# 168 extra turns of the identity on TensorE ahead of and inside the first maxima fill

## The chip, the cores and the metric

The kernel runs on one NeuronCore of a Trainium2 chip. The metric is the device time of one execution in microseconds, a median of three runs. The profile is one execution taken by the hardware profiler; its span runs from the first to the last instruction that it records, and its own time is a little longer than its span.

## The reference

One transformer block on `x` of 4 x 1024 tokens by 128 features, in float32. The attention has 16 heads of 8 features; the feed-forward part quantizes its operands to FP4 in blocks of 16.

```
mod = silu(c) @ wmod                       # six rows per batch
h   = layernorm(x) * (1 + ca) + sa
q, k, v = h @ Wq.T, h @ Wk.T + bk, h @ Wv.T
attn = softmax(q k.T / sqrt(8)) v          # per head
x   = x + ga * (attn @ Wo.T + bo)
h   = layernorm(x) * (1 + cb) + sb
x   = x + gb * fp4_ffn(h)                  # gate, up, silu, down
```

## The kernel before

The 4096 tokens are cut into 8 chunks of 512 queries, the 16 heads into 4 groups of 4. One chunk and one group make a step (32 steps); a step walks over 8 key tiles of 128 keys. Every engine has its own program, written out by hand, and runs it strictly in the order of the code; semaphores join the engines.

The softmax needs a row maximum ahead of the exponentials. TensorE computes scores twice. First `mx` (L468) multiplies queries by keys with 62 of the 128 rows of the array for 128 queries of one head: two matmuls of 512 keys into one of two double banks `mx_ps`, and VectorE takes the maximum over the 1024 keys (`mx_read`, L1241, one reduce into `nm`). Such a pair of matmuls and its reduce are a unit, numbered from 0; here reduce 5 is the reduce of unit 5. A bank of `mx_ps` is written again when the reduce of two units earlier has ended (`mxfree`). Then `scores` (L505) computes keys by queries with the maxima as extra rows, into the three `ring` banks; ScalarE exponentiates them (L917, into `prob`), and `weighted` (L412) sums them against the values into `o_ps`.

The maxima run `LEAD` = 12 key tiles ahead of the scores, two units for each key tile. So before the first step, units 0 to 23 run by themselves: this is the maxima fill, with nothing else on TensorE but one turn. The 16 maxima of the first step are split by VectorE behind reduce 15 (`m_split`, L1248 and L1250), turned by TensorE behind unit 18 (`m_turn`), copied by ScalarE and written by four DMAs of SyncE into `qop` (L335); the first `scores` waits for these. From step 0 on TensorE issues a score, half a unit, a score, half a unit and so on, with the weighted sums of the key tile before behind the second pair. In the first key tiles of step 0 VectorE also takes statistics of a later chunk (L1198, L1202) between its reduces.

Ahead of the fill TensorE turns weights and the first two normalized chunks, projects them, and computes four modulation rows (`ring<-wmod`). The projected queries and keys go to DRAM and come back as `qop` and `kop` for the heads' layout. Unit 0 waits for that load.

`turn` is TensorE's transpose (L409): the input is loaded as weights and the identity `ident` is streamed. Until the first `weighted` nothing uses the bank `o_ps`; VectorE has set it to zero once at the start (L1187), since the weighted sums write 9 of every 32 rows, and the first weighted sum of a step overwrites what stands in those rows.

Of the kernel before, what the change touches and what calls it, by code (L numbers as in the profile page):

```python
# [13 lines left out]
P = 128  # L14
# [24 lines left out]
def adaln_block(nc, x_d, wq_d, wk_d, bk_d, wv_d, wo_d, bo_d, wg_d, wu_d, wd_d, c_d, wmod_d, out_d):  # L39
# [21 lines left out]
    with ExitStack() as ctx:  # L61
        def sb(name, shape, dt=F32):
            return ctx.enter_context(nc.sbuf_tensor(name, shape, dt))

        def psum(name, cols=512):
            return ctx.enter_context(nc.psum_tensor(name, [P, cols], F32))
# [5 lines left out]
        ident = sb("ident", [P, P])  # L72
# [103 lines left out]
        o_ps = psum("o_ps")  # L176
# [106 lines left out]
        def unit(u):  # L283

            j, kap, s = u // 16, u // 2 % 8, u % 2
            return j, 1 - s, kap // 4, kap % 4
# [4 lines left out]
        def mxbank(key):  # L291
            return mx_ps[MN[key] % 2]
# [114 lines left out]
        def _(pe):  # L407
            def turn(out, in_, rows=P):
                return nc.tensor.transpose(out, in_, ident[0:rows, 0:rows])  # L409
# [9 lines left out]
            def mxfree(key):  # L419

                need(pe, s_mxe, MN[key] - 1)
                return mxbank(key)
# [36 lines left out]
            def mx(u, half):  # L459
                j, a, v, q = unit(u)  # L460
                g = j % NG
                if half == 0:
                    if u % 16 == 0:

                        pe.wait_ge(s_kq[g], 32 * (j // NG + 1) + 32 * (j // NG // 2 + 1))
                    mxfree(("mx", u))
                rows = slice(HALF * a, HALF * a + MROWS)
                last = nc.tensor.matmul(mxbank(("mx", u))[:, half * 512:(half + 1) * 512],  # L468
                                        qop[rows, 2 * g + v, q * P:(q + 1) * P].bitcast(F32R),
                                        kop[rows, 2 * g + v, half * 512:(half + 1) * 512].bitcast(F32R), start=True, stop=True)  # L470
                if half == 1:
                    last.then_inc(s_mxf, 1)

            def m_turn(j):
                ps = free(("nmT", j))
                pe.wait_ge(s_nml, j + 1)
                turn(ps[0:2 * NR * QT, 0:P], nmhl[:, :, :].rearrange("p s n -> p (s n)")).then_inc(s_full, 1)
# [12 lines left out]

            pe.wait_ge(s_col, 2)
            pe.wait_ge(s_fill, 5)
            for u in range(2 * LEAD):
                for half in range(2):
                    mx(u, half)
                if u == 18:
                    m_turn(0)

# [1077 lines left out]
```

## Time and profile before

| | us |
|---|---|
| median of 3 runs | 890.71 (890.68 to 890.84) |
| profiled execution, own time | 890.88 |
| profiled execution, span | 889.2 |
| TensorE matmul busy | 833.2 (94%) |
| VectorE busy | 758.9 (85%) |
| ScalarE busy | 660.6 (74%) |
| GpSimd busy | 361.6 (41%) |

The busy share of TensorE is an average: a matmul counts as busy from its start to its modelled end, also where the clock is at its lower level. The profile gives the granted clock of TensorE for any stretch, 1.00 for 2.4 GHz and 0.50 for 1.2 GHz. The mean over the whole span is 0.96.

### The profile page before, as it was taken

How to read it: one execution, taken by the hardware profiler on the slowest of the kernel's cores; microseconds unless marked ns; L12 is line 12 of the kernel's file. 1: busy time of each engine (PE TensorE's matmuls, PEld its weight loads, DVE VectorE, ACT ScalarE, POOL GpSimd, SP SyncE). 2: the span in 40 equal slices, each digit the busy share in tenths (PEclk: the TensorE clock that was granted, in tenths of full speed). 3: DMA queues.
4: the chain of work that ended last, by engine and by line, in shares of the span. 5: the costliest groups of instructions: out<-in, count | busy, mean ns of one | idle time of the engine just before them, and what ended most of it. 6: DMA issues, size and time to landing. Idle time of an engine off the chain costs nothing.

```text
span 889.2 us, 14134 instructions
## 1 busy us (share of the span) xinstructions
PE 833.2 (94%) x5050; PEld 336.9 (38%) x5050; DVE 758.9 (85%) x1017; ACT 660.6 (74%) x1310; POOL 361.6 (41%) x370
## 2 busy tenths in 40 slices
PE   5599899999999999999999999999999999999985
PEld 3243333333333433344333433344333433343444
DVE  6497998888998889987998889887998889896776
ACT  6016778888878788887878788887878787887831
POOL 1001152153583537454583537434581528433000
PEclk9559999999999999999999999999999999999976
DMA  3910300042113001042113001041110000000000
GB/s 108 277 39 2 119 25 14 25 131 49 37 49 108 23 4 27 24 132 49 49 50 108 14 1 29 22 132 37 49 49 14 13 21 18 14 2 1 25 1 24
DMA packets 33229, 42.54 MB, mean 48 GB/s; under 512 B 3908, under 2 KB 18696, under 8 KB 33160
## 3 DMA queue, kind: packets, MB, share of 16 engines
q1 hardware_dynamic: 33160, 41.65, 16.0%
q8 instruction: 40, 0.66, 0.3%
q14 instruction: 29, 0.24, 0.1%
HBM read 22.24 MB, written 18.87 MB: 46 GB/s over the span
## 4 chain that ended last, share of the span: by engine, by line
PE 71%; DVE 19%; ACT 4%; issue 3%; DMA 1%; SPq 0%; POOL 0%; DVEq 0%; POOLq 0%
PE ring L505 29%; PE o_ps L412 24%; DVE nm L1241 12%; PE ring L412 9%; PE ring L409 5%; ACT prob L917 3%; PE mx L468 3%; PE mx L412 1%; DVE hmax L1336 1%; DMA kparts<-prob 1%; PE ring L529 1%; DVE hsc L1341 1%; DVE gc L1349 1%; DMA kop<-kparts 0%; DVE qop L1184 0%
## 5 line engine op out<-in xcount | busy, mean ns | idle before, releaser
L1241 DVE TENSOR_REDUCE nm<-mx 128x1 f32<-128x1024 f32 x512 | 614.2, 1215 | 96.4 <-PE mx L468 93.1
L917 ACT ACTIVATE prob<-ring 128x512 f32<-128x512 f32 x992 | 530.2, 601 | 116.3 <-PE ring L505 114.1
L468 PE MATMUL mx<-kop,qop 62*128 62x512 f32 x1024 | 402.0, 469 | 19.4 <-DVE nm L1241 9.3
L505 PE MATMUL ring<-qop,kop 64*128 64x512 f32 x992 | 378.0, 455 | 10.3 <-ACT prob L917 8.7
L412 PE MATMUL o_ps<-prob,vst 128*9 128x512 f32 (+1 forms) x2112 | 270.1, 583 | 1.5 <-ACT osb L758 1.1
L505 PEld LDWEIGHTS ring<-qop,kop 64*128 64x128 f32 x992 | 162.2, 185 | 285.2 <-ACT prob L917 256.8
L468 PEld LDWEIGHTS mx<-kop,qop 62*128 62x128 f32 x1024 | 169.8, 191 | 53.2 <-DVE nm L1241 35.9
L412 PEld LDWEIGHTS o_ps<-prob,vst 128*9 128x9 f32 x2112 | 31.4, 88 | 77.0 <-ACT prob L917 31.3
L1078 POOL TENSOR_TENSOR attn<-nsb,rden 128x128 f32<-128x128 f32 x31 | 12.7, 409 | 107.8 <-DVE rden L1256 107.8
L990 POOL TENSOR_TENSOR parts<-raw,parts 128x512 f32<-128x512 f32 x12 | 15.3, 1277 | 67.3 <-DVE parts L1213 67.3
L1091 POOL TENSOR_SCALAR tg<-gc 128x352 f32<-128x352 f32 x24 | 33.3, 1388 | 19.9 <-DVE gc L1349 19.9
L758 ACT ACTIVATE shift<-ring 32x128 f32<-32x128 f32 x32 | 8.6, 268 | 41.6 <-PE ring L409 41.1
L1085 POOL TENSOR_TENSOR th<-hh,hinv 128x352 f32<-128x352 f32 x24 | 18.4, 789 | 34.9 <-DVE hinv L1344 34.9
L997 POOL TENSOR_TENSOR prs<-pve,negpow 128x4 f32<-128x4 f32 x6 | 6.2, 1030 | 57.8 <-PE ring L505 57.8
L409 PE MATMUL ring<-ident,hq 128*128 128x128 f32 (+1 forms) x100 | 17.7, 311 | 10.6 <-DVE hq L1371 6.8
L1064 POOL TENSOR_TENSOR tg<-th,gc 128x352 f32<-128x352 f32 x24 | 22.5, 936 | 9.5 <-ACT gc L758 9.5
L1069 POOL TENSOR_TENSOR hh<-th,uc 128x352 f32<-128x352 f32 x24 | 22.5, 939 | 7.8 <-ACT uc L758 6.4
L1043 POOL TENSOR_TENSOR xqa<-h,ainv 128x512 f32<-128x512 f32 x7 | 7.4, 1061 | 42.4 <-DVE ainv L1323 42.4
L758 ACT ACTIVATE osb<-o_ps 128x512 f32<-128x512 f32 (+1 forms) x33 | 19.3, 585 | 5.4 <-PE o_ps L412 4.6
L1098 POOL TENSOR_TENSOR th<-uc,tg 128x352 f32<-128x352 f32 x24 | 22.6, 940 | 1.9
L1066 POOL TENSOR_TENSOR th<-tg,gc 128x352 f32<-128x352 f32 x24 | 22.6, 940 | 1.9
L1096 POOL TENSOR_TENSOR uc<-th,tg 128x352 f32<-128x352 f32 x24 | 22.5, 938 | 2.0
(178 smaller groups left out, 771.1 us busy)
## 6 DMA issues: line engine op xcount, KB each, us to landing
qop<-qparts SPq DMA_DIRECT2D x64, 128.0 KB, 3.7
kop<-kparts SPq DMA_DIRECT2D x32, 256.0 KB, 3.9
kparts<-parts SPq DMA_DIRECT2D x14, 512.0 KB, 3.7
qparts<-parts SPq DMA_DIRECT2D x14, 512.0 KB, 4.2
xin<-in_L_attn_x SPq DMA_DIRECT2D x8, 256.0 KB, 3.2
qop<-shift SPq DMA_DIRECT2D x128, 4.0 KB
xres<-in_L_attn_x SPq DMA_DIRECT2D x8, 256.0 KB, 2.9
out<-res SPq DMA_DIRECT2D x7, 256.0 KB, 2.6
```

Of the source, the lines that this page charges most:

```text
L409: return nc.tensor.transpose(out, in_, ident[0:rows, 0:rows])
L412: return nc.tensor.matmul(out, w, m, start=start, stop=stop, skip_group_check=True)
L468: last = nc.tensor.matmul(mxbank(("mx", u))[:, half * 512:(half + 1) * 512], qop[rows, 2 * g + v, q * P:(q + 1) * P].bitcast(F32R), kop[ro ...
L505: nc.tensor.matmul(free(("st", i, kt, idx))[:, :], kop[at:at + SROWS, 2 * g + r // 2, kt * P:(kt + 1) * P].bitcast(F32R), qop[at:at + SROW ...
L758: return nc.scalar.activation(out, in_, ACT.Identity, **kw)
L917: nc.scalar.activation(prob[:, kt % 2, head(i, kt, idx), :], ps[:, :], ACT.Exp, scale=SCALE).then_inc(s_emp, 1)
L1064: tt(tg[:, t, :], th[:, t, :], gc[:, t, :], ALU.mult).then_inc(s_tg0, 1)
L1066: tt(th[:, t, :], tg[:, t, :], gc[:, t, :], ALU.add).then_inc(s_tg, 1)
L1069: tt(hh[:, quarter(t)], th[:, t, :], uc[:, t, :], ALU.mult).then_inc(s_hh, 1)
L1091: ts(hmg[:, el], hex_[:, el], MAGIC, MAGIC, ALU.mult, ALU.max).then_inc(s_hmg, 1)
L1098: tt(hqa[:, el], hqb[:, el], hmg[:, el], ALU.subtract).then_inc(s_hq2, 1)
L1241: v.tensor_reduce(nm[:, j % 2, col:col + 1], mxbank(("mx", u))[:, :], AX_X, ALU.max, negate=True).then_inc(s_mxe, 1)
```

## The change

TensorE gets a helper that turns the identity into the first 128 columns of `o_ps`. It is called with 72 behind the four modulation rows, at the place where TensorE would go on to wait for the first load of keys, and with 4 behind each of the 24 units of the fill. Nothing reads the result as such: the rows that the weighted sums don't write now hold zeros and ones instead of zeros. No wait, DMA or instruction of another engine is added or moved.

```diff
             pe.wait_ge(s_col, 2)
             pe.wait_ge(s_fill, 5)
+            def stir(n):
+
+                for _ in range(n):
+                    turn(o_ps[:, 0:P], ident[:, :])
+
+            stir(72)
             for u in range(2 * LEAD):
                 for half in range(2):
                     mx(u, half)
+                stir(4)
                 if u == 18:
                     m_turn(0)
```

On TensorE at the start of the fill, before (each row is an instruction or a run of equal ones; `kq_in0` is the load of the first keys and queries, `mx_read` is VectorE's reduce):

```order
L412 MATMUL ring<-wmod,hq 128x512 [waits ring_read] x3
L468 MATMUL mx<-kop,qop 128x512 [waits kq_in0,fills,col_tabs]
L468 MATMUL mx<-kop,qop 128x512 x3
L468 MATMUL mx<-kop,qop 128x512 [waits mx_read]
L468 MATMUL mx<-kop,qop 128x512
```

The same place now:

```order
L412 MATMUL ring<-wmod,hq 128x512 [waits ring_read] x3
L409 MATMUL o_ps<-ident 128x128 [waits fills,col_tabs]
L409 MATMUL o_ps<-ident 128x128 x71
L468 MATMUL mx<-kop,qop 128x512 [waits kq_in0]
L468 MATMUL mx<-kop,qop 128x512
L409 MATMUL o_ps<-ident 128x128 x4
L468 MATMUL mx<-kop,qop 128x512 x2
L409 MATMUL o_ps<-ident 128x128 x4
L468 MATMUL mx<-kop,qop 128x512 [waits mx_read]
```

The 72 turns stand ahead of the wait for the load, and units 0 and 1 are no longer back to back.

On TensorE at the end of the fill, before, from the last unit on (`shift_in0` is the load of the turned maxima):

```order
L468 MATMUL mx<-kop,qop 128x512 [waits mx_read]
L468 MATMUL mx<-kop,qop 128x512
L505 MATMUL ring<-qop,kop 128x512 [waits ring_read,shift_in0]
L468 MATMUL mx<-kop,qop 128x512 [waits mx_read]
L505 MATMUL ring<-qop,kop 128x512 [waits ring_read]
```

The same place now (L512 is the line that was L505):

```order
L468 MATMUL mx<-kop,qop 128x512 [waits mx_read]
L468 MATMUL mx<-kop,qop 128x512
L409 MATMUL o_ps<-ident 128x128 x4
L512 MATMUL ring<-qop,kop 128x512 [waits ring_read,shift_in0]
L468 MATMUL mx<-kop,qop 128x512 [waits mx_read]
L512 MATMUL ring<-qop,kop 128x512 [waits ring_read]
```

Four turns stand between the last unit and the first score; behind them the order is as it was.

## Rows read from the trace of the kernel before

**Rows 1.** Busy time by stretch: stretch, length, busy of each engine (instructions), clock, DMA.

```profile
26.00:27.00 1.00, 0.00 (x0) 0.00 (x0) 0.00 (x0) 0.00 (x0) 0.00 (x0) 0.68 1.08 387
32.50:64.50 32.00, 28.47 (x54) 12.74 (x54) 28.60 (x27) 0.96 (x3) 0.00 (x0) 0.50 0.49 125
64.50:70.50 6.00, 6.00 (x24) 2.57 (x23) 5.05 (x11) 3.58 (x8) 0.00 (x0) 0.50 0.00 0
71.00:96.50 25.50, 24.18 (x143) 8.51 (x135) 19.99 (x25) 18.61 (x38) 5.61 (x5) 1.00 0.12 43
...
872.90:889.00 16.10, 8.53 (x36) 7.13 (x34) 8.75 (x17) 1.73 (x4) 0.00 (x0) 0.50 0.06 17
```

**Rows 2.** Chain that ended last, at the fill's start: start us, us, what.

```profile
28.50 3.95 DMA kop<-kparts
...
32.59 1.24 PE mx L468 x4
33.83 1.22 DVE nm L1241
...
35.09 1.23 PE mx L468 x2
```

**Rows 3.** VectorE's timeline, fill and step 0: start, us, instruction, [idle before <-releaser].

```profile
33.81 2.36 DVE L1241 TENSOR_REDUCE nm<-mx 128x1 f32<-128x1024 f32 x2 [12.16 <-PE mx L468]
...
51.55 2.36 DVE L1241 TENSOR_REDUCE nm<-mx 128x1 f32<-128x1024 f32 x2 [0.18 <-PE mx L468]
...
54.24 2.35 DVE L1241 TENSOR_REDUCE nm<-mx 128x1 f32<-128x1024 f32 x2
...
63.30 2.36 DVE L1241 TENSOR_REDUCE nm<-mx 128x1 f32<-128x1024 f32 x2 [0.18 <-PE mx L468]
...
69.98 1.23 DVE L1241 TENSOR_REDUCE nm<-mx 128x1 f32<-128x1024 f32 x1 [0.85 <-PE mx L468]
```

**Rows 4.** VectorE's timeline, three reduces back to back at granted clock 1.00.

```profile
112.27 3.42 DVE L1241 TENSOR_REDUCE nm<-mx 128x1 f32<-128x1024 f32 x3
```

**Rows 5.** TensorE's timeline, end of the fill and step 0; the last at 98 us.

```profile
62.05 1.22 PE L468 MATMUL mx<-kop,qop 62*128 62x512 f32 x2 [0.18 <-DVE nm L1241]
63.07 0.62 PE L505 MATMUL ring<-qop,kop 64*128 64x512 f32 x1
...
66.86 1.89 PE L412 MATMUL o_ps<-prob,vst 128*9 128x512 f32 x8
...
70.85 1.05 PE L412 MATMUL o_ps<-prob,vst 128*9 128x512 f32 x8
...
73.49 1.05 PE L412 MATMUL o_ps<-prob,vst 128*9 128x512 f32 x8
...
98.02 0.73 PE L468 MATMUL mx<-kop,qop 62*128 62x512 f32 x2
```

**Rows 6.** TensorE's timeline, turns at 1.00 and at 0.50, from four starting points.

```profile
862.76 0.93 PE L409 MATMUL ring<-ident,hq 128*128 128x128 f32 x7
...
863.20 0.49 PE L409 MATMUL ring<-ident,hq 128*96 128x128 f32 x3
...
881.43 1.54 PE L409 MATMUL ring<-ident,hq 128*128 128x128 f32 x6 [3.87 <-DVE hq L1371]
...
882.13 0.85 PE L409 MATMUL ring<-ident,hq 128*128 128x128 f32 x3
...
883.55 2.90 PE L412 MATMUL mx<-wdg,hqT 128*128 128x128 f32 x12 [0.57 <-issue]
```

**Rows 7.** TensorE's timeline before the fill.

```profile
13.32 1.12 PE L409 MATMUL ring<-ident,prob 128*128 128x128 f32 x4 [0.52 <-DVE prob L1226]
14.23 2.83 PE L412 MATMUL ring<-pxm,wT 128*128 128x512 f32 x4
...
20.40 3.60 PE L412 MATMUL ring<-wmod,hq 128*128 128x512 f32 x8
```

**Rows 8.** SyncE's queue, the DMAs of the first turned maxima.

```profile
57.38 2.78 SPq L335 DMA_DIRECT2D qop<-shift  x4
```

## The prediction

> **What bounds the kernel now.** I read the busy time by stretch first, with the granted clock of TensorE beside it. The clock falls between 26 and 27 us, two to three microseconds after the last modulation row has ended at 24.0, and then reads 0.50 for the whole fill and the first key tiles of step 0, until 70.5; from 71 on it is 1.00 [rows 1, 7]. TensorE is called busy for 28.47 us of the 32 of the fill, and that did not bring the clock back. What it did just before the rise was to run weighted sums, scores and maxima with no gap, from 66.86 on [rows 1, 5]. So the kernel pays for the low clock in one place that can be reached: 32.5 to 70.5 us.
>
> Then the chain of waits of that place. Unit 0 starts at 32.59, when the load of keys has landed at 32.45 (28.50 + 3.95). From there the chain hops: a pair of matmuls 1.23 us, a reduce 1.22 to 1.24, a pair, a reduce [rows 2]. TensorE and VectorE each stand close to the other, and neither covers the hand-over: VectorE idles 0.18 us before every second reduce, because at 0.50 the pair takes longer than a reduce [rows 3]. VectorE by itself needs less. Two reduces back to back last 2.36, one alone 1.23, so they start 1.13 to 1.14 apart; at clock 1.00 three last 3.42, which is (3.42 - 1.23) / 2 = 1.10 apart [rows 3, 4]. A pair at 1.00 lasts 0.73 from start to end [rows 5]. At the high clock the fill is bound by VectorE alone.
>
> **The change, part by part.**
>
> *The 72 turns.* They start behind the last modulation row. Eight matmuls of those rows last 3.60 us, 0.45 each at most, and the last ends at 24.0, so the first turn can follow at about 23.5 [rows 7]. Seven turns from 862.76 last 0.93 and the last three from 863.20 last 0.49, so four turns take 0.44: 0.11 each at 1.00. From 881.43 at 0.50, three turns take 882.13 - 881.43 = 0.70: 0.23 each [rows 6]. 72 x 0.11 = 7.9 us: they end at about 31.5 and unit 0 is not held up, 1.1 us to spare against 32.59. Their cover is TensorE's idle time between 24.0 and 32.59 and nothing else; if the clock falls at 26.4 all the same, some 26 turns are through by then, the other 46 take 10.6 us, and unit 0 starts at about 37.0, 4.4 late. I take no cost, with 4.4 as the other end.
>
> *Does the clock stay up?* The trace has no stretch of turns alone, so this is the unknown, bounded on one side by the clock as it is and on the other by 1.00 throughout. For its staying up: the fall before came when TensorE had gone idle, and now it is never idle there for more than the last 1.1 us. In the fill each unit has two matmuls and four turns, so the engine streams for most of VectorE's 1.1 us; from 71 on the clock holds through step 0, where TensorE also waits between bursts [rows 1]. And if it did fall once, the 0.50 unit below would leave no gaps, like the stretch at 66.86 after which it rose.
>
> The Trainium skill, "TensorE: Matmul & The Clock Gate", Part 4 (PE-mode transpose), speaks against the change: it says of transposes that the full clock does not engage, since such a transpose "doesn't count as PE-busy the same way". By that rule the 72 turns would not hold the clock, and the time would be that of the first rival. The trace leans the other way without settling it: around 14 to 17 us four projection matmuls last 2.83, and the eight of equal shape at 20.40 last 3.60, so the engine sped up there behind four turns of 1.12 and part of these projections; at the end, twelve matmuls without a turn among them last 2.90 and the clock stays at 0.50 [rows 1, 6, 7].
>
> *The first unit.* Reduce 0 starts 33.81 - 32.59 = 1.22 after the pair's start; at 1.00 the pair lasts 0.73. Gain about 0.5 [rows 2, 3, 5].
>
> *The fill.* From the start of reduce 0 (33.81) to that of reduce 23 (63.30) before: 29.49 us. After: 23 steps of VectorE, plus the split of the maxima, which makes the step from reduce 15 (51.55 + 1.14 = 52.69) to reduce 16 (54.24) 1.55 instead of 1.14, so 0.41 more. With 1.14 this is 26.2 + 0.4 = 26.6, with 1.10 it is 25.7. Gain 2.9 to 3.8 [rows 3, 4]. It needs TensorE to do a unit in less than 1.1 us. The pair 0.73 less its drain is about 0.55 of issue: a turn of 128 columns starts every 0.11 yet ends 0.49 - 2 x 0.11 = 0.27 after its start, so a drain is about 0.17 [rows 5, 6]. Four turns add 0.44: 0.99. That leaves 0.1 of slack; should the change between turns and maxima cost 0.1 to 0.2 more, a unit would be 1.1 to 1.2 and take back up to 24 x 0.1 = 2.4. I expect none or little of it: the next pair starts when the reduce of two units earlier ends, while the reduce between runs, so only the rate counts, not the latency.
>
> *Scores start.* The four turns behind unit 23 delay the first score by 0.44, and the four behind unit 18 delay the turn of the maxima by as much, on which ScalarE's copy and SyncE's four DMAs (2.78 us, from 57.38) hang [rows 8]. Before, the first score came at 63.07 straight behind the last unit, whose matmuls took 1.02 of TensorE [rows 5]; it did not wait for these DMAs. Both ends move earlier with the fill, about equally, and VectorE still has reduce 23 and 24 to do then. No cost, 0.3 at most.
>
> *Step 0.* At 0.50, TensorE makes VectorE wait 0.85 before reduce 27 at 69.98 [rows 3]; at 1.00 the matmuls are ahead. Gain up to 0.85. What is late next is TensorE's own round of scores, exponentials and weighted sums, 73.49 - 70.85 = 2.64 per key tile [rows 5], against 2.2 to 2.3 for two reduces; it starts from 3.3 to 4.2 us earlier and has its own gain from the clock over the first two key tiles, so it comes to that point at least as early as VectorE. Behind it the work is the same as before and moves as a whole.
>
> Sum: 0.5 + 2.9 to 3.8 + 0.85 = 4.25 to 5.15 earlier, less up to 0.3 to 0.5 for the turns' changes. I take 4.4. From the profiled execution's own time, 890.9, this is 886.5; it lies 0.2 above the median of the runs, so against that 886.3.
>
> **The rivals.**
>
> *The turns do not hold the clock.* Then the price is on the other side. 4.4 us for the late start, and a unit of the fill becomes 1.02 for the pair (62.05 to 63.07) plus 4 x 0.23 = 1.94 of TensorE, against 2.53 / 2 = 1.27 now (51.55 + 2.36 + the 0.18 of idle) [rows 3, 5, 6]: 24 x 0.67 = 16. Total about 911. Between this and the forecast the sign turns at a low-clock share of the fill of about 4.4 / (4.4 + 20.4) = 0.18, some 5 us. For it: that 28 us of busy fill did not bring the clock up. Against it: the sped-up projections, and that the fall followed idleness. 0.13. The page named above is on its side.
>
> *It holds in part:* the clock stays for the 72 turns but falls once within the fill and rises again, or falls first and is brought back early by the gapless fill. Each microsecond at 0.50 in the fill loses 1 - 1.12 / 1.94 = 0.4; 4 to 8 us lose 1.7 to 3.4. Time 887.5 to 889.5. 0.10.
>
> *It is hidden anyway:* the clock holds, but TensorE with its turns cannot do a unit faster than 1.27, or step 0 takes the gain back. Time 890.3 to 891.5. Against it: the unit's 0.99, and that VectorE and TensorE both come early into step 0. 0.05.
>
> **How the numbers follow.** The forecast has 0.72, and 885.3 to 887.5 by its own bounds. The held-in-part case reaches 889.5; with it I hold about 0.8, so the range is 885.2 to 889.5. 0.2% is 1.8 us, about what a measurement can tell from no change. Forecast and most of the second rival lie more than that below 890.7: faster 0.80. Same: the hidden case and the rest of the second, 0.07. Slower: 0.13.
>
> **What would show it.** Granted clock 1.00 from 24 to 71 us; 72 turns ended before 32; unit 0 at 32.6; reduces 1.10 to 1.14 apart with no idle time behind TensorE; reduce 23 starting at 59.1 to 60.0 instead of 63.3; weighted sums of key tile 1 about 4.5 earlier than 70.85; the rest displaced by as much. A clock of 0.50 during the turns, unit 0 behind 33, or reduces about 1.9 apart would make it wrong.

## The result and the profile after

The changed kernel takes 889.41 us (median of 20 runs, 889.09 to 890.16) against 890.66 (890.07 to 891.04): a ratio of 0.9986, 95% interval 0.9980 to 0.9992. It is faster by 1.25 us, 0.14%, where 4.4 us were forecast. The profiled execution took 889.16 us, its span is 887.3. Against the one of before (890.88) that is 1.7 less; the two executions lie at opposite ends of their runs, so the traces show some 0.5 us more gain than the medians.

The busy time by stretch of the changed kernel, as in [rows 1]:

```profile
24.00:26.00 2.00, 2.00 (x21) 2.00 (x20) 0.00 (x0) 0.49 (x1) 0.00 (x0) 1.00 1.02 377
26.00:27.00 1.00, 1.00 (x12) 1.00 (x11) 0.00 (x0) 0.00 (x0) 0.00 (x0) 1.00 1.08 375
...
32.50:64.50 32.00, 31.72 (x153) 18.07 (x153) 30.35 (x27) 1.34 (x4) 0.00 (x0) 1.00 0.49 127
64.50:70.50 6.00, 5.55 (x35) 2.03 (x33) 5.86 (x13) 4.42 (x10) 0.00 (x0) 1.00 0.00 0
...
71.00:96.50 25.50, 24.13 (x142) 8.53 (x144) 20.09 (x23) 18.60 (x37) 5.61 (x5) 1.00 0.18 65
```

The granted clock is 1.00 from 24 us on, through the turns, the fill and step 0. The change does to the clock what it says. TensorE's timeline, at the place of [rows 2]:

```profile
23.70 8.02 PE L409 MATMUL o_ps<-ident 128*128 128x128 f32 x72
32.78 0.73 PE L468 MATMUL mx<-kop,qop 62*128 62x512 f32 x2 [1.05 <-DMA kop<-kparts]
33.44 0.66 PE L409 MATMUL o_ps<-ident 128*128 128x128 f32 x4
34.02 0.73 PE L468 MATMUL mx<-kop,qop 62*128 62x512 f32 x2
34.68 0.66 PE L409 MATMUL o_ps<-ident 128*128 128x128 f32 x4
```

The 72 turns end at 31.72 and unit 0 still waits for its load for 1.05 us. But the load landed 0.28 later in this execution than in that of before (32.73 against 32.45). SyncE's issues of it, before and after, and the instruction queue's transfers between 24 and 33 us, of which the trace of before has none:

```profile
28.16 1.72 SPq L321 DMA_DIRECT2D kop<-kparts  x4
...
28.13 2.70 SPq L321 DMA_DIRECT2D kop<-kparts  x4
...
q8 instruction: 1, 0.02, 0.8%
```

Four issues take 2.70 us instead of 1.72, and one piece of code (16 KB) is fetched in the same stretch. The traces of the experiments below agree: in all seven that keep the 72 turns in this place the fetch is there and the load takes 4.19 to 4.56 us (4.26 here); in the two that do not, it is missing and the load takes 3.94 and 4.00 (3.95 before). So the later load goes with the turns. That the fetch is what holds the issues up was not tested by itself.

VectorE's timeline, answering to [rows 3]:

```profile
33.54 19.93 DVE L1248 TENSOR_REDUCE nm<-mx 128x1 f32<-128x1024 f32 x16 [12.02 <-PE mx L468]
...
53.80 11.03 DVE L1248 TENSOR_REDUCE nm<-mx 128x1 f32<-128x1024 f32 x9
...
68.22 1.19 DVE L1248 TENSOR_REDUCE nm<-mx 128x1 f32<-128x1024 f32 x1
```

Sixteen reduces last 19.93: (19.93 - 1.22) / 15 = 1.247 us apart, where 1.10 to 1.14 were expected and 1.27 stood before. Reduce 24 ends at 53.80 + 11.03 = 64.83, so reduce 23 starts near 62.4 instead of 63.30. Reduce 27 starts at 68.22 instead of 69.98. From there on VectorE's reduces and the end of the kernel come 1.8 us earlier than before.

What bounds the fill now stands in the chain that ended last (start, length, what):

```profile
34.09 0.66 PE mx L468 x2
34.75 0.59 PE o_ps L409 x4
35.34 0.66 PE mx L468 x2
36.00 0.59 PE o_ps L409 x4
```

The chain no longer hops to VectorE. It stays on TensorE: 0.66 for a pair, 0.59 for four turns, 1.25 together. The turns that keep the clock up have become the fill's bound.

### The profile page after: what moved, and what is told of

The parts are those of the page before. It is cut to its first block, busy times and chain, and to the rows that moved or that the text cites. A ratio compares the mean times of both kernels' runs of the same rounds, so it can differ in the third digit from the quotient of the medians.

```text
span 887.3 us, 14470 instructions
## 1 busy us (share of the span) xinstructions
PE 840.2 (95%) x5218; PEld 347.9 (39%) x5218; DVE 759.6 (86%) x1017; ACT 660.2 (74%) x1310; POOL 361.6 (41%) x370
## 4 chain that ended last, share of the span: by engine, by line
PE 72%; DVE 18%; ACT 4%; issue 3%; DMA 1%; SPq 0%; POOL 0%; DVEq 0%; POOLq 0%
PE ring L512 28%; PE o_ps L412 23%; DVE nm L1248 11%; PE ring L412 9%; PE ring L409 5%; PE mx L468 4%; ACT prob L924 3%; PE o_ps L409 2%; PE mx L412 1%; DVE hmax L1343 1%; DMA kparts<-prob 1%; PE ring L536 1%; DVE hsc L1348 1%; DVE gc L1356 1%; DMA kop<-kparts 0%
## 5 line engine op out<-in xcount | busy, mean ns | idle before, releaser
L468 PE MATMUL mx<-kop,qop 62*128 62x512 f32 x1024 | 390.8, 454 | 9.2 <-DVE nm L1248 6.9
L512 PE MATMUL ring<-qop,kop 64*128 64x512 f32 x992 | 376.6, 453 | 10.4 <-ACT prob L924 8.9
L512 PEld LDWEIGHTS ring<-qop,kop 64*128 64x128 f32 x992 | 160.9, 184 | 284.4 <-ACT prob L924 257.4
L468 PEld LDWEIGHTS mx<-kop,qop 62*128 62x128 f32 x1024 | 164.3, 184 | 32.1 <-DVE nm L1248 20.2
L409 PE MATMUL o_ps<-ident 128*128 128x128 f32 x168 | 23.8, 281 | 0.0
```

The lines of the kernel that those rows point to most:

```text
L512: nc.tensor.matmul(free(("st", i, kt, idx))[:, :], kop[at:at + SROWS, 2 * g + r // 2, kt * P:(kt + 1) * P].bitcast(F32R), qop[at:at + SROW ...
```

## The experiments

All are the changed kernel with an edit at the calls of `stir`. Times are medians, beside runs of the kernel before on the same chip.

### More turns per unit: what a turn costs, and what comes on top

```diff
-                stir(4)
+                stir(8)
```

> 72 turns and 8 per unit, which measures the price of a turn and of a change apart. Theory A: clock 1.00, units 1.25 + 4 x 0.11 = 1.69 apart, reduces wait for TensorE each time; fill 23 x 0.44 = 10 us longer than in the changed kernel: about 899. Rival (the 1.25 is not set by the turns): units stay near 1.25.

899.79 us, a single run, at granted clock 1.00 throughout the fill. VectorE's timeline:

```profile
35.40 1.22 DVE L1248 TENSOR_REDUCE nm<-mx 128x1 f32<-128x1024 f32 x1 [0.46 <-PE mx L468]
37.09 1.23 DVE L1248 TENSOR_REDUCE nm<-mx 128x1 f32<-128x1024 f32 x1 [0.46 <-PE mx L468]
38.77 1.23 DVE L1248 TENSOR_REDUCE nm<-mx 128x1 f32<-128x1024 f32 x1 [0.46 <-PE mx L468]
```

Reduces are 1.68 to 1.69 apart and wait 0.46 for TensorE each time. Four more turns cost 0.44: 0.11 each, as predicted. So a unit without turns would be 1.247 - 0.44 = 0.81. Streaming accounts for at most 0.46 of it (a pair lasts 0.73 where a single one of its matmuls lasts 0.50 in the same timelines, so at most 0.23 each). At least 0.35 remains, and does not grow with the number of turns: it belongs to going from maxima to turns and back.

The weight loads of the changed kernel show where they are:

```profile
45.24 0.29 PEld L468 LDWEIGHTS mx<-kop,qop 62*128 62x128 f32 x2 [0.17 <-issue]
45.90 0.42 PEld L409 LDWEIGHTS o_ps<-ident 128*128 128x128 f32 x4 [0.36 <-issue]
46.49 0.29 PEld L468 LDWEIGHTS mx<-kop,qop 62*128 62x128 f32 x2 [0.17 <-issue]
```

Within a run of turns the next load runs under the turn before. At a change it does not: the load unit idles, 0.36 and 0.17 us, and starts its load only when the matmul before has all but ended (the pair that starts at 45.24 and lasts 0.73 ends at 45.97, and the turns' load starts at 45.90).

### Fewer turns per unit

```diff
-                stir(4)
+                stir(2)
```

> 72 turns ahead of the fill as in the changed kernel, but 2 per unit instead of 4. Theory A (in the changed kernel TensorE's own unit, 0.66 us for the pair and 0.59 for the four turns, bounds the fill; a turn costs 0.11 and each change between maxima and turns costs more than the prediction gave it): a unit falls to 1.25 - 2 x 0.11 = 1.03, under VectorE's 1.10 to 1.14, so reduces start 1.10 to 1.14 apart, reduce 23 starts at 59.5 to 60.2, and the kernel ends about 2.2 to 3 us before the changed one: 886.4 to 887.2. Theory B (VectorE's reduces are slowed by TensorE's writes into another bank): reduces stay about 1.2 apart and little is gained, 888.5 to 889.4. Theory C (fewer turns no longer hold the clock): granted clock 0.50 in part of the fill, 889 to 892.

899.81 us (896.12 to 900.70), ratio 1.0096, interval 1.0080 to 1.0113: slower than before. VectorE's timeline and the clock by stretch:

```profile
33.71 12.54 DVE L1248 TENSOR_REDUCE nm<-mx 128x1 f32<-128x1024 f32 x11 [11.31 <-PE mx L468]
...
48.20 1.22 DVE L1248 TENSOR_REDUCE nm<-mx 128x1 f32<-128x1024 f32 x1 [0.54 <-PE mx L468]
49.96 1.22 DVE L1248 TENSOR_REDUCE nm<-mx 128x1 f32<-128x1024 f32 x1 [0.54 <-PE mx L468]
```

```profile
42.00:44.00 2.00, 1.96 (x8) 0.77 (x7) 2.00 (x3) 0.00 (x0) 0.00 (x0) 1.00 1.08 337
44.00:45.00 1.00, 0.96 (x5) 0.49 (x4) 1.00 (x1) 0.00 (x0) 0.00 (x0) 0.96 1.08 279
45.00:46.00 1.00, 1.00 (x4) 0.50 (x2) 1.00 (x2) 0.00 (x0) 0.00 (x0) 0.50 0.70 209
```

Theories A and C hold, one after the other. The first eleven reduces are (12.54 - 1.22) / 10 = 1.13 apart: with two turns VectorE bounds the fill, and its reduces are not slowed by TensorE's writes into another bank. Then, at 44.9, the clock falls to 0.50, and a unit takes 1.76 for the rest of the fill, so the time is some 8 us beyond the 889 to 892 that theory C gave. This is the fastest of the five runs; the slower ones have a lower mean clock (0.960 to 0.966 against 0.970). Two turns are light enough, but do not hold the clock.

```diff
-                stir(4)
+                stir(3)
```

> 72 turns and 3 per unit. TensorE's unit is 0.81 + 3 x 0.11 = 1.14, level with VectorE. If the clock holds: about 886.6 to 887.2. If it falls as with 2 turns: units of about 2.0 us for the rest of the fill, 893 to 902. The two runs at 2 and 4 turns leave this open.

886.85 us (886.47 to 887.72), ratio 0.9958, interval 0.9946 to 0.9971. VectorE's timeline:

```profile
33.71 18.30 DVE L1248 TENSOR_REDUCE nm<-mx 128x1 f32<-128x1024 f32 x16 [11.05 <-PE mx L468]
...
52.34 10.27 DVE L1248 TENSOR_REDUCE nm<-mx 128x1 f32<-128x1024 f32 x9
```

Reduces are (18.30 - 1.22) / 15 = 1.14 apart, the clock is 1.00 through the fill, and the time is within 0.6 us of the 886.3 predicted for four turns. The gain over the kernel before is 3.9 us. One turn fewer in each unit is worth twice what the whole change brought.

```diff
-                stir(4)
```

> The 72 turns alone, none per unit. Theory A: if the clock holds through the fill with maxima alone, reduces are 1.10 to 1.14 apart and the time is that of two turns per unit, 886.4 to 887.2. Theory C (the turns in the units are what holds it): granted clock 1.00 up to some point early in the fill and 0.50 behind it; units 1.27 apart there as in the kernel before; 889.5 to 890.7.

890.35 us (889.76 to 890.62), ratio 0.9996, interval 0.9987 to 1.0005: no difference. The clock and the reduces:

```profile
34.00:38.00 4.00, 2.37 (x6) 1.09 (x6) 4.00 (x4) 0.00 (x0) 0.00 (x0) 0.82 1.04 265
38.00:42.00 4.00, 3.82 (x7) 1.49 (x6) 3.65 (x4) 0.00 (x0) 0.00 (x0) 0.50 1.04 290
```

```profile
33.67 4.62 DVE L1247 TENSOR_REDUCE nm<-mx 128x1 f32<-128x1024 f32 x4 [12.06 <-PE mx L468]
38.46 2.36 DVE L1247 TENSOR_REDUCE nm<-mx 128x1 f32<-128x1024 f32 x2 [0.18 <-PE mx L468]
```

Four reduces run 1.13 apart; the clock falls between 34 and 38, and then the old pattern is back, with 0.18 of idle time for every two reduces. The 72 turns by themselves buy the first units and no more; the turns inside the units carry the clock.

### The same turns in half as many bursts

```diff
-                stir(4)
+                if u % 2 == 1:
+                    stir(8)
```

> The same 72 and the same 96 turns, but 8 behind every second unit instead of 4 behind each, so TensorE changes between maxima and turns half as often. Theory (a turn costs 0.11, the pair 0.43, and the two changes of a unit together 0.38, from the spacings with 4 and with 8 turns): TensorE needs (2 x 0.43 + 8 x 0.11 + 0.38) / 2 = 1.06 us per unit, so VectorE bounds the fill with reduces 1.13 apart; the clock holds, as there are no fewer turns per microsecond than in the changed kernel; reduce 23 starts near 60, the end is about 2.3 to 2.9 us before the changed kernel: 886.5 to 887.1. Rival (the extra belongs to each turn or each unit, not to the change): reduces stay 1.2 or more apart, 888.5 to 889.5. Rival (bursts do not hold the clock): 0.50 in part of the fill, 895 or more.

888.55 us (888.03 to 889.79), ratio 0.9976, interval 0.9967 to 0.9985. The clock holds, and half the changes are gone, but only part of the expected gain came. VectorE's and TensorE's timelines:

```profile
33.97 4.62 DVE L1249 TENSOR_REDUCE nm<-mx 128x1 f32<-128x1024 f32 x4 [11.86 <-PE mx L468]
38.82 4.62 DVE L1249 TENSOR_REDUCE nm<-mx 128x1 f32<-128x1024 f32 x4 [0.24 <-PE mx L468]
```

```profile
40.32 0.73 PE L468 MATMUL mx<-kop,qop 62*128 62x512 f32 x2
41.23 0.73 PE L468 MATMUL mx<-kop,qop 62*128 62x512 f32 x2 [0.18 <-DVE nm L1249]
41.89 1.09 PE L409 MATMUL o_ps<-ident 128*128 128x128 f32 x8
42.92 1.31 PE L468 MATMUL mx<-kop,qop 62*128 62x512 f32 x4
```

Four reduces take 38.82 - 33.97 = 4.85, 1.21 apart: better than 1.247, not the 1.13 expected. My 1.06 for TensorE was a rate; with two banks the second unit of a pair waits for a reduce (0.18), the eight turns stand behind it, and the unit behind those comes late for VectorE by 0.24. The time by itself does not decide, as the first rival's range (1.2 or more apart, 888.5 to 889.5) holds it too. The timeline does: eight turns take 42.92 - 41.89 = 1.03 us to the next pair, where two bursts of four take 2 x 0.59 = 1.18, so 0.15 goes with the burst and not with the turn. The arithmetic of bursts was wrong.

### Is it the turn, or any change?

```diff
-                stir(4)
+                for _ in range(2):
+                    times(o_ps[:, 0:P], ident[:, :], ident[:, :])
```

> 72 turns ahead as in the changed kernel; behind each unit two plain matmuls of the identity in place of four turns. Each is issued as two passes of 128 columns, so TensorE streams the same four times 0.11 us. If the 0.38 us that the changes cost in a unit belong to any change between the maxima's matmuls and others (weights that are loaded only when the matmul before has streamed out): units 1.25 apart, 889.2 to 889.6. If they belong to turns alone: units 1.13 apart, bound by VectorE, 886.5 to 887.

890.29 us, a single run. VectorE's and TensorE's timelines:

```profile
33.46 20.74 DVE L1249 TENSOR_REDUCE nm<-mx 128x1 f32<-128x1024 f32 x16 [12.02 <-PE mx L468]
```

```profile
37.90 0.73 PE L468 MATMUL mx<-kop,qop 62*128 62x512 f32 x2
38.56 0.71 PE L412 MATMUL o_ps<-ident 128*128 128x128 f32 x4
39.20 0.73 PE L468 MATMUL mx<-kop,qop 62*128 62x512 f32 x2
```

Units are (20.74 - 1.22) / 15 = 1.30 apart, beyond the 1.25 expected if any change pays, and far from the 1.13 expected if only turns do: the pair takes 0.66 as with turns, and the four passes 0.64 instead of 0.59. Plain matmuls of full weights between the maxima pay at least as much; transposing is not what costs.

### What turns do to the clock

```diff
-            stir(72)
```

> No 72 turns, 4 per unit. The clock falls at about 26.4 as before. Theory A: at 0.50 a unit is 1.02 for the pair plus 4 x 0.21 to 0.23 plus the changes, 1.9 to 2.2 us; TensorE then never pauses and the clock comes back within the first few units: 890.5 to 892. Rival (turns do not count towards the rise): the fill stays at 0.50, 24 x 0.7 to 0.9 = 17 to 22 us longer, 906 to 913.

912.50 us (912.19 to 913.36), ratio 1.0248, interval 1.0232 to 1.0264. The whole fill by stretch, and two reduces of it:

```profile
34.00:86.00 52.00, 52.00 (x145) 28.99 (x146) 29.61 (x26) 0.27 (x1) 0.00 (x0) 0.50 0.27 71
```

```profile
36.06 1.23 DVE L1247 TENSOR_REDUCE nm<-mx 128x1 f32<-128x1024 f32 x1 [0.97 <-PE mx L468]
38.25 1.22 DVE L1247 TENSOR_REDUCE nm<-mx 128x1 f32<-128x1024 f32 x1 [0.97 <-PE mx L468]
```

TensorE is busy for 52.00 us of 52 and the clock stays at 0.50. Units take 2.19. The mixture that holds the clock at 1.00 does not raise it from 0.50 in these 52 us. My expectation that a gapless fill brings the clock back was wrong.

```diff
-            stir(72)
+            pe.wait_ge(s_kq[0], 64)
+            stir(40)
```

> The turns ahead of the fill are put behind the wait for the first keys, so the clock has fallen to 0.50 before they start, and there are 40 of them; 4 per unit stay. If turns alone raise the clock: the granted clock goes to 1.00 within the 40 turns, which then take 5 to 8 us, and the fill runs as in the changed kernel: 894 to 898. If turns do not raise it (the rule of the Trainium skill's page on the clock gate): 40 x 0.21 = 8.5 us at 0.50 and then units 2.19 apart as without the turns ahead: 921.

896.29 us, a single run. The clock by stretch, and the turns:

```profile
34.00:36.00 2.00, 2.00 (x12) 2.00 (x11) 0.00 (x0) 0.00 (x0) 0.00 (x0) 0.50 1.10 255
36.00:38.00 2.00, 2.00 (x14) 2.00 (x13) 0.00 (x0) 0.00 (x0) 0.00 (x0) 0.63 1.03 237
38.00:40.00 2.00, 2.00 (x17) 1.64 (x15) 0.00 (x0) 0.00 (x0) 0.00 (x0) 1.00 1.05 239
```

```profile
32.70 6.88 PE L409 MATMUL o_ps<-ident 128*128 128x128 f32 x40 [8.28 <-DMA kop<-kparts]
```

Here the clock is at 0.50 when the turns begin, nothing but turns runs, and within them it goes to 1.00, after which the fill is that of the changed kernel, 6.7 us late. Turns of float32 by themselves raise the clock here. What the Trainium skill says of them ("TensorE: Matmul & The Clock Gate", Part 4), that the full clock does not engage for transposes, does not hold for these; the measurement decides.

### A version that beats both

```diff
-                stir(4)
+                stir(3)
...
             for h in range(2):
 
+                stir((28, 50)[h])
                 pe.wait_ge(e_hq, h + 3)
```

> 72 turns and 3 per unit (the best fill so far), and turns also where TensorE waits at the end of the kernel, at granted clock 0.50 so far: 28 and 50 of them ahead of the wait for the last two quantized halves. If they hold the clock there, the last six turns and twelve matmuls of the down projection, 1.54 + 0.57 + 2.90 us at 0.50, take about 0.8 + 0.5 + 1.5: 884.3 to 884.8 against 886.85 with 3 per unit alone. If the clock is at 0.50 when they start and they do not raise it in time, the 50 turns take 10.7 us where some 6 are free: 889 to 892.

885.04 us (884.88 to 885.36), ratio 0.9933, interval 0.9919 to 0.9947: 5.8 us faster than before. The end of TensorE's timeline, against [rows 6]:

```profile
864.64 3.22 PE L409 MATMUL o_ps<-ident 128*128 128x128 f32 x28
868.76 0.88 PE L409 MATMUL ring<-ident,hq 128*128 128x128 f32 x6 [0.90 <-DVE hq L1379]
...
871.83 5.62 PE L409 MATMUL o_ps<-ident 128*128 128x128 f32 x50
877.51 0.88 PE L409 MATMUL ring<-ident,hq 128*128 128x128 f32 x6
879.17 1.57 PE L412 MATMUL mx<-wdg,hqT 128*128 128x128 f32 x12 [0.78 <-issue]
```

The last six turns and twelve matmuls end 3.23 us after they begin (877.51 to 880.74) where before they took 881.43 to 886.45, 5.02 us; the granted clock is 1.00 from 864 to 883 us. The time is a little above the 884.3 to 884.8 expected: these 3.23 us had been put at 2.8, as the hand-over between the turns and the matmuls takes 0.78 and not 0.5. The turns lie in a stretch in which TensorE waits for VectorE for several microseconds (3.87 in [rows 6]), and cost nothing; but the 50 end at 877.45, just as VectorE's last `hq` does, so no more would fit.

## Why the prediction was wrong

- **What bounds the kernel:** as read. A low clock from 26.4 to 70.5, and TensorE and VectorE handing over to each other.
- **The 72 turns, no cost:** right for TensorE, 8.02 us for 7.9, with 1.05 us to spare for 1.1. But the load that unit 0 waits for landed 0.28 later (and later in every run with these turns), and unit 0 started 0.19 later (32.78 against 32.59). The prediction took the load's landing as fixed.
- **The clock stays up:** right for 4 turns per unit, and the first rival (about 911) did not come. One of the reasons given for it was wrong: that a fall would mend itself in a gapless fill. Without the 72 turns the clock did not come back in 52 us. That this run's 912.5 is close to the rival's 911 is luck: the rival counted 4.4 for a late start, which this run does not have, and 1.94 for a unit, which took 2.19.
- **The first unit, 0.5:** right. Reduce 0 starts 33.54 - 32.78 = 0.76 after the unit's start instead of 1.22. The later start took 0.2 back.
- **The fill, 2.9 to 3.8: the step that failed.** It gained about 0.7. The prediction's condition was that TensorE does a unit in less than 1.1, and it put the unit at 0.99, "about 0.55 of issue" for the pair and 0.44 for the turns. It measured 0.66 and 0.59. The step allowed 0.1 to 0.2 more for the changes between turns and maxima and called it likely little or none; the unit came out 0.26 above the 0.99, beyond that allowance, so that TensorE, and not VectorE, bounds the fill. The sum took off 0.3 to 0.5 for the changes; the fill fell short by at least 2.2. The mechanism stood in the text; the term was mis-sized. The test of it is the run with three turns: 1.14 per unit and 886.85. VectorE's 1.10 was not reached either: where it bounds the fill, with two turns and with none, its reduces are 1.13 apart, so 3.1 was the most to be had.
- **The rivals and the range:** what came is nearest to the third rival, which was given 0.05. The clock holds, and TensorE with its turns does a unit in 1.247, hardly faster than the 1.27 of before; against that rival stood the 0.99. The time lies below its 890.3, as the first unit, the fill and step 0 each gave something. That 889.41 lies within 885.2 to 889.5 is luck: this end of the range was held for a clock that falls in part of the fill, and it did not fall.
- **"Only the rate counts":** true of the changed kernel, where TensorE never pauses; not of bursts of eight, where a unit came late by 0.24.
- **Scores start, no cost:** right. The first score follows the last four turns directly, at 62.9.
- **Step 0, 0.85:** right. The lead of 0.9 at reduce 23 is 1.76 at reduce 27.
- **The rest moves as a whole:** right, 1.8 us all the way to the end.

So 0.5 - 0.2 + 0.7 + 0.8 = 1.8 in the traces in place of 4.4, and nearly all of the difference lies in one term, the fill.

## What to carry to other kernels

Filler work that keeps TensorE's clock up is free only where TensorE waits longer than the filler takes, changes included; in a loop in which two engines are nearly level it must be priced per turn and per change, and tuned by one turn at a time: here 2 were too few (899.8), 3 right (886.9), 4 too many (889.4). Price a short burst from a trace where it stands between work of another kind, from the start of the one kind to the start of the next; the pitch inside a run leaves out what the changes cost. And look for the long waits at the end of a kernel first: there the same filler paid with no such balance.

## What the runs showed of the hardware that was not expected

- A change between maxima (62 rows of weights) and turns or plain matmuls (128 rows) costs TensorE at least 0.35 us there and back at clock 1.00, as the next weights are not loaded under the running matmul. Two pairs with no turn between them do overlap: the units use the two halves of the array's rows by turns, and with no turns per unit the four matmuls of units 0 and 1 last 0.74 us together (from 32.90), where one pair lasts 0.73. That points to the rows; which property does it, the rows, the operand type or another, was not tried.
- Busy time does not tell whether the clock rises: 52.00 us of 52 busy with maxima and turns left it at 0.50, while turns alone raised it within about 5 us. Maxima alone let it fall between 34 and 38 us, though they followed 8 us of turns, two turns per unit let it fall at 44.9, three and four held it. Why the maxima count for less was not tried.
- With two turns per unit five runs spread over 4.6 us, from 896.12 to 900.70, against 0.5 to 1.8 us for the other kernels with several runs.
- With the 72 turns a load that they do not touch lands later, by 0.3 us in the changed kernel: SyncE's issues of it take longer in a stretch in which a piece of code is fetched.
